# Cross-attention with softmax over the tokens: values and normalisation on 13 token tiles in place of 16 batches

## The diff under test

Up to U nothing changes: scores, softmax and weighted context still go by batches. U_hi, U_lo and the added-up probabilities are now kept for all 1,600 tokens in a row, and everything behind them (sum of weights, values, bias, residual, statistics, scale, store) goes by 13 tiles of that row: the first of 64 tokens, the other twelve of 128. A tile is worked on in the turn of the batch in which its last token lies. These are the batches 0, 1, 3, 4, 5, 7, 8, 9, 10, 12, 13, 14 and 15; for the batches 2, 6 and 11 no tile ends, so that turns 5, 9 and 14 have no values and no row work, and turns 4, 8 and 13 no sum of weights. The matmuls of the values keep 512 columns and 6 per tile. The three broadcast rows are loaded for 128 partitions in place of 100. To make room, several buffers take the place of setup buffers that are no longer read. In the unrolled tail, tiles 9 to 12 take the places of batches 12 to 15.

```diff
+    NT = -(-B * T // P)
+    HEAD = B * T - (NT - 1) * P
...
-        wq_hi = sb("wq_hi", [P, EC, E], F32R)
-        wq_lo = sb("wq_lo", [P, EC, E], F32R)
+        wq_parts = sb("wq_parts", [P, 2, EC * E], F32R)
...
-        bv_rows = sb("bv_rows", [T, E])
-        gamma_rows = sb("gamma_rows", [T, E])
-        beta_rows = sb("beta_rows", [T, E])
+        bv_rows = sb("bv_rows", [P, E])
+        gamma_rows = sb("gamma_rows", [P, E])
+        beta_rows = sb("beta_rows", [P, E])
...
-        probsum = sb("probsum", [P, 2, T])
-        U_hi = sb("U_hi", [P, 2, LC * T], F32R)
-        U_lo = sb("U_lo", [P, 2, LC * T], F32R)
-        wsum = sb("wsum", [T, 2])
-        bvw = sb("bvw", [T, 2, E])
-        resid = sb("resid", [T, 2, E])
-        y = sb("y", [T, 2, E])
-        stats = sb("stats", [T, 2, 6])
-        meanvar = sb("meanvar", [T, 2, 2])
-        vareps = sb("vareps", [T, 2])
-        rstd = sb("rstd", [T, 2])
-        centred = sb("centred", [T, 2, E])
-        scaled = sb("scaled", [T, 2, E])
-        result = sb("result", [T, 2, E])
+        probsum = sb("probsum", [P, B * T])
+        U_lo = sb("U_lo", [P, LC, B * T], F32R)
+        wsum = sb("wsum", [P, 2])
...
+        wq_hi = wq_parts[:, 0, :].rearrange("p (f e) -> p f e", e=E)
+        wq_lo = wq_parts[:, 1, :].rearrange("p (f e) -> p f e", e=E)
+        U_hi = wq_parts[:, :, 0:B * T]
+        bvw = wkT.rearrange("p c l -> p (c l)")[:, 0:2 * E].rearrange("p (q e) -> p q e", e=E)
+        y = wv_in
+        centred = wqT[:, 0:2, :]
+        scaled = wqT[:, 2:4, :]
+        x_rows = x.rearrange("b t e -> (b t) e")
+        out_rows = out.rearrange("b t e -> (b t) e")
+
+        def tile_from(j):
+            return 0 if j == 0 else HEAD + (j - 1) * P
+
+        def tile_rows(j):
+            return HEAD if j == 0 else P
+
+        def tokens(j):
+            return slice(tile_from(j), tile_from(j) + tile_rows(j))
+
+        def last_batch(j):
+            return (tile_from(j) + tile_rows(j) - 1) // T
+
+        def tile_of(b):
+
+            return next((j for j in range(NT) if last_batch(j) == b), None)
+
+        def batch_tokens(b):
+            return slice(b * T, (b + 1) * T)
...
-            def load_x(b, q):
-                sp.dma_start(x_in[:, q, :], x[b, :, :]).then_inc(x_loaded[q], 16)
+            def load_x(j):
+                sp.dma_start(x_in[0:tile_rows(j), j % 2, :], x_rows[tokens(j), :]).then_inc(x_loaded[j % 2], 16)
...
-                sp.dma_start(there[:, :], array.partition_broadcast(T)).then_inc(rows_in, 16)
+                sp.dma_start(there[:, :], array.partition_broadcast(P)).then_inc(rows_in, 16)
...
-                next_x(b - 1, (b - 1) % 2)
+                if tile_of(b - 1) is not None:
+                    next_x(tile_of(b - 1))
...
-            def weight_sum(b, q):
-                pe.wait_ge(probsum_set, b + 1)
-                if b > 0:
-                    pe.wait_ge(wsum_set, b)
-                nc.tensor.matmul(ps_w[0:T, 0:1], probsum[0:MP, q, :], ones[0:MP, 0:1], start=True, stop=True).then_inc(wsum_done, 1)
-
-            def values(b, q):
-                pe.wait_ge(Uhi_set, b + 1)
-                pe.wait_ge(Ulo_set, b + 1)
-                if not first_two(b):
-                    pe.wait_ge(y_set, b - 1)
+            def weight_sum(j):
+                pe.wait_ge(probsum_set, last_batch(j) + 1)
+                if j > 0:
+                    pe.wait_ge(wsum_set, j)
+                nc.tensor.matmul(ps_w[0:tile_rows(j), 0:1], probsum[0:MP, tokens(j)], ones[0:MP, 0:1],
+                                 start=True, stop=True).then_inc(wsum_done, 1)
+
+            def values(j):
+                q = j % 2
+                pe.wait_ge(Uhi_set, last_batch(j) + 1)
+                pe.wait_ge(Ulo_set, last_batch(j) + 1)
+                if j >= 2:
+                    pe.wait_ge(y_set, j - 1)
                 n = 0
                 for upart, vpart in ((U_hi, Wv_hi), (U_hi, Wv_lo), (U_lo, Wv_hi)):
                     for l in range(LC):
-                        last = nc.tensor.matmul(ps_Y[0:T, q, :], upart[:, q, l * T:(l + 1) * T], vpart[:, l, :],
+                        last = nc.tensor.matmul(ps_Y[0:tile_rows(j), q, :], upart[:, l, tokens(j)], vpart[:, l, :],
                                                 start=(n == 0), stop=(n == 3 * LC - 1))
                         n += 1
                 last.then_inc(Y_done, 1)
...
             def turn(b, q):
                 if exists(b):
                     scores_of(b, q)
-                if exists(b - 3):
-                    values(b - 3, 1 - q)
+                if tile_of(b - 3) is not None:
+                    values(tile_of(b - 3))
                 if exists(b - 2):
                     weighted_ctx(b - 2, q)
-                    weight_sum(b - 2, q)
+                if tile_of(b - 2) is not None:
+                    weight_sum(tile_of(b - 2))
...
-            weight_sum(B - 2, 0)
-            values(B - 3, 1)
-            values(B - 2, 0)
-            weight_sum(B - 1, 1)
+            weight_sum(NT - 2)
+            values(NT - 3)
+            values(NT - 2)
+            weight_sum(NT - 1)
...
-            pe.wait_ge(y_set, B - 2)
+            pe.wait_ge(y_set, NT - 2)
             for l in range(LC):
                 for upart, vpart in ((U_hi, Wv_hi), (U_hi, Wv_lo), (U_lo, Wv_hi)):
                     if upart is U_lo:
                         pe.wait_ge(last_Ulo_set, l + 1)
                     else:
                         pe.wait_ge(last_Uhi_set, l + 1)
-                    last = nc.tensor.matmul(ps_Y[0:T, 1, :], upart[:, 1, l * T:(l + 1) * T], vpart[:, l, :],
+                    last = nc.tensor.matmul(ps_Y[:, (NT - 1) % 2, :], upart[:, l, tokens(NT - 1)], vpart[:, l, :],
...
             def upper_U(b, q):
                 act.wait_ge(U_done, b + 1)
-                if not first_two(b):
-                    act.wait_ge(Y_done, b - 1)
-                nc.scalar.activation(U_hi[:, q, :], ps_U[:, q, 0:LC * T], ACT.Copy).then_inc(Uhi_set, 1)
...
+                nc.scalar.activation(U_hi[:, :, batch_tokens(b)],
+                                     ps_U[:, q, 0:LC * T].rearrange("p (l t) -> p l t", t=T),
+                                     ACT.Copy).then_inc(Uhi_set, 1)
+
+            def value_bias(j):
+                q, n = j % 2, tile_rows(j)
+                act.wait_ge(wsum_done, j + 1)
...
             def turn(b, q):
                 if exists(b - 3):
                     upper_U(b - 3, 1 - q)
-                    value_bias(b - 3, 1 - q)
-                if exists(b - 4):
-                    scale_rows(b - 4, q)
-                if exists(b):
-                    exponentials(b, q)
-                    if exists(b - 4):
-                        store(b - 4, q)
+                if tile_of(b - 3) is not None:
+                    value_bias(tile_of(b - 3))
+                if tile_of(b - 4) is not None:
+                    scale_rows(tile_of(b - 4))
+                exponentials(b, q)
+                if tile_of(b - 4) is not None:
+                    store(tile_of(b - 4))
...
-                nc.vector.tensor_reduce(probsum[0:MP, q, :], prob[0:MP, q, :].rearrange("p (c t) -> p t c", t=T),
+                nc.vector.tensor_reduce(probsum[0:MP, batch_tokens(b)], prob[0:MP, q, :].rearrange("p (c t) -> p t c", t=T),
...
             def lower_U(b, q):
                 dve.wait_ge(Uhi_set, b + 1)
-                nc.vector.tensor_tensor(U_lo[:, q, :], ps_U[:, q, 0:LC * T], U_hi[:, q, :].bitcast(F32),
...
+                nc.vector.tensor_tensor(U_lo[:, :, batch_tokens(b)],
+                                        ps_U[:, q, 0:LC * T].rearrange("p (l t) -> p l t", t=T),
+                                        U_hi[:, :, batch_tokens(b)].bitcast(F32), ALU.subtract).then_inc(Ulo_set, 1)
...
             def turn(b, q):
-                if exists(b - 1):
-                    normaliser(b - 1, 1 - q)
+                j = tile_of(b - 3)
+                normaliser(b - 1, 1 - q)
                 if exists(b - 3):
                     lower_U(b - 3, 1 - q)
-                if exists(b):
-                    maxima(b, q)
-                if exists(b - 3):
-                    add_residual(b - 3, 1 - q)
-                    row_stats(b - 3, 1 - q)
-                if exists(b - 1):
-                    chunk_sum(b - 1, 1 - q)
-                if exists(b - 3):
-                    centre(b - 3, 1 - q)
+                maxima(b, q)
+                if j is not None:
+                    add_residual(j)
+                    row_stats(j)
+                chunk_sum(b - 1, 1 - q)
+                if j is not None:
+                    centre(j)
...
             def turn(b, q):
-                if exists(b - 4):
-                    inverse_deviation(b - 4, q)
-                if exists(b - 3):
-                    residual(b - 3, 1 - q)
-                if exists(b - 4):
-                    finish(b - 4, q)
+                if tile_of(b - 4) is not None:
```

(204 more changed lines are left out.)

17 lines of the change are left out of this document (removed).

## What the kernel has to compute

```
q = x @ Wq + bq                      # 16 x 100 x 512
k = ctx @ Wk + bk                    # 16 x 722 x 512
v = ctx @ Wv + bv
w = softmax(q k^T / sqrt(512), over the 100 tokens)
y = w @ v + x                        # 16 x 100 x 512
out = (y - mean(y)) * rsqrt(var(y) + 1e-6) * gamma + beta
```

## Baseline

| what | value |
|---|---|
| time, median of 3 runs | 151.85 us |
| the profiled execution, time | 151.6 us |
| the profiled execution, span | 149.8 us |
| PE (matmul) busy | 138.9 us, 93% |
| PEld (weight load) busy | 130.7 us, 87% |
| DVE (VectorE) busy | 119.8 us, 80% |
| POOL (GpSimd) busy | 87.5 us, 58% |
| ACT (ScalarE) busy | 85.8 us, 57% |
| moved by DMA | 37.14 MB, 248 GB/s on average |
| chain that ended last | PE 70%, DVE 14%, POOL 6%, DMA 3% |

### Profiler output for the unedited kernel

The page is one execution under the profiler, slowest core; times in us unless marked ns, Lnnn a source line. Parts: engine busy times, 40 slices in busy tenths (PEclk is TensorE's granted clock), DMA queues, the critical chain, the costliest instruction groups (busy, mean ns, idle before and its releaser), DMA issues.

```text
span 149.8 us, 3112 instructions
## 1 busy us (share of the span) xinstructions
PE 138.9 (93%) x1070; PEld 130.7 (87%) x1070; DVE 119.8 (80%) x227; ACT 85.8 (57%) x292; POOL 87.5 (58%) x78
## 2 busy tenths in 40 slices
PE   7899999899899999999999999999999999999900
PEld 7789999798898989999998989899998989897700
DVE  0799989699777888779697978779697968777981
ACT  4468365289527937575573938475573938474410
POOL 0350049809032495866849494856749494859880
PEclk9999999999999999999999999999999999999996
DMA  4999659998065579889888989999888984653123
GB/s 136 296 352 418 275 154 285 377 293 322 25 209 198 193 285 334 288 267 306 265 263 305 267 321 280 322 257 335 263 260 284 285 308 122 241 190 114 55 69 95
DMA packets 11336, 37.14 MB, mean 248 GB/s; under 512 B 1422, under 2 KB 1934, under 8 KB 11322
## 3 DMA queue, kind: packets, MB, share of 16 engines
q1 hardware_dynamic: 9714, 34.50, 69.1%
q10 hardware_dynamic: 1608, 2.46, 4.6%
HBM read 33.68 MB, written 3.28 MB: 247 GB/s over the span
## 4 chain that ended last, share of the span: by engine, by line
PE 70%; DVE 14%; POOL 6%; DMA 3%; issue 2%; ACT 1%; SPq 1%; POOLq 1%; DVEq 0%
PE ps_U L372 27%; PE ps_S L358 26%; PE ps_Y L391 12%; DVE xu L624 6%; PE ps_U L333 3%; POOL result L810 3%; DMA wkT<-WkT 3%; DVE xT_lo L612 2%; POOL resid L800 2%; DVE wq_lo L598 2%; DVE wkq L604 1%; DVE W_lo L708 1%; PE ps_w L381 1%; POOL prob L790 1%; ACT xu_hi L483 1%
## 5 line engine op out<-in xcount | busy, mean ns | idle before, releaser
L494 ACT ACTIVATE expo<-scores,negmax 121x100 f32<-121x100 f32 x96 | 35.0, 366 | 26.6 <-DVE negmax L644 26.6
L358 PE MATMUL ps_S<-G,ctxT_in 128*121 128x100 f32 (+1 forms) x384 | 43.7, 270 | 0.6 <-DVE scores L640 0.6
L372 PEld LDWEIGHTS ps_U<-prob,ctx_in 121*128 121x128 f32 x360 | 42.4, 192 | 1.5
L358 PEld LDWEIGHTS ps_S<-G,ctxT_in 128*121 128x121 f32 (+1 forms) x384 | 41.9, 185 | 0.9 <-issue 0.9
L372 PE MATMUL ps_U<-prob,ctx_in 121*128 121x100 f32 x360 | 42.4, 274 | 0.0
L804 POOL TENSOR_TENSOR rstd<-vareps,neg_half 100x1 f32<-100x1 f32 x16 | 15.4, 960 | 27.5 <-DVE vareps L680 25.5
L790 POOL TENSOR_TENSOR prob<-expo,rinv 121x600 f32<-121x600 f32 x16 | 19.0, 1189 | 9.0 <-DVE rinv L651 9.0
L800 POOL TENSOR_TENSOR resid<-x_in,bvw 100x512 f32<-100x512 f32 x16 | 20.4, 1273 | 4.6 <-ACT bvw L511 4.4
L640 DVE TENSOR_TENSOR scores<-ps_S,c_rows 121x600 f32<-121x600 f32 x16 | 12.5, 782 | 13.2 <-issue 11.8
L657 DVE TENSOR_REDUCE probsum<-prob 121x100 f32<-121x600 f32 x16 | 19.8, 1239 | 1.0 <-POOL prob L790 0.6
L810 POOL TENSOR_TENSOR result<-scaled,beta_rows 100x512 f32<-100x512 f32 x15 | 19.3, 1291 | 0.0
(11 more groups left out here) (92 smaller groups left out, 184.1 us busy)
## 6 DMA issues: line engine op xcount, KB each, us to landing
ctx_in<-ctx SPq DMA_DIRECT2D x16, 768.0 KB, 6.4
ctxT_in<-ctxT SPq DMA_DIRECT2D x16, 722.0 KB, 6.6
xT_in<-xT SPq DMA_DIRECT2D x8, 400.0 KB, 5.9
x_in<-x SPq DMA_DIRECT2D x16, 200.0 KB
out<-result ACTq DMA_DIRECT2D x12, 200.0 KB
wqT<-WqT SPq DMA_DIRECT2D x4, 256.0 KB, 3.4
out<-result SPq DMA_DIRECT2D x3, 200.0 KB
wkT<-WkT SPq DMA_DIRECT2D x4, 128.0 KB, 3.9
```

Of the source, the lines that this page charges most:

```text
L358: last = nc.tensor.matmul(ps_scores(c)[0:rows(c), :], ctxT_in[:, q, l * M + c * MP:l * M + c * MP + rows(c)], G[:, l, bass.ds(b * T, T)], ...
L372: last = nc.tensor.matmul(ps_U[:, q, l * T:(l + 1) * T], ctx_in[0:rows(c), q, c, l * P:(l + 1) * P], prob[0:rows(c), q, c * T:(c + 1) * T] ...
L494: last = nc.scalar.activation(expo[0:MP, q, c * T:(c + 1) * T], scores[0:MP, q, c * T:(c + 1) * T], ACT.Exp, bias=negmax[0:MP, q, c:c + 1] ...
```

## Forecast, written ahead of the run

TensorE was taken as the bound; three sets of values (1.40 us each) and three sums of weights (0.09 us each), 4.5 us, less 0.2 us allowed for losses, took 151.85 us to 147.6 us, range 147.1 to 149.3 us.

## Timing with the edit

Faster: a run takes 2.5% less time than it did.

The kernel with the change takes 148.09 us (median of 4 runs, 148.08 to 148.29), the one before 151.79 us (median of 4, 151.61 to 151.87): the ratio is 0.9753, 95% interval 0.9732 to 0.9773. The profiled execution after has a span of 146.2 us, against 149.8 us.

The account below looks back on a forecast made before the run.

Parts of the forecast that it names:

- TensorE bounds the middle, and three sets of values and three sums of weights come off it, 4.5 us: In the stretch where TensorE is always busy, 3 x 1.40 us of values and 3 x 0.09 us of sums go.
- More rows cost nothing: In a set of values, a tile has six matmuls over 512 columns, as a batch has, so more rows add no time.
- In the turn behind a short one U_lo is ready some 2.3 us in, ahead of the values at 2.61 us: Behind a turn 1.4 us shorter, U_lo comes about 2.3 us in; the values want it at 2.61 us, so it just fits.
- 0.2 us for that and for the wider broadcasts: Allowance of 0.2 us in all for U_lo's wait in turns behind short ones and for the wider broadcasts.
- The tail only moves earlier: The tail has the same pieces in the same order, so it should only move earlier.
- DMA might run full, with a time near 152.6 us: Rival: full queues land context late, TensorE waits in many turns, near 152.6 us; slower by over 0.2% given 0.04.

## Review

### Why the prediction was right on the time, and where its sum was off

The kernel got faster, from 151.79 to 148.09 us, and **the main cause is TensorE time**: three sets of values fewer, each six matmuls of 512 columns that take 1.40 us on 100 rows and 1.41 us on 128, on an engine that is busy all the time in that part of the kernel. With three such sets given back to TensorE alone, and all other engines left at 13 tiles, the kernel took 152.3 us, 4.2 us more than the changed one and 0.3% more than the one before. From the scores of batch 5 to those of batch 15 it then took 67.65 us, against 67.57 us before the change. So the row work saved on VectorE, ScalarE and GpSimd was worth nothing.

The prediction forecast 147.6 us, with 147.1 to 149.3 us as its range. Its steps:

- *TensorE bounds the middle, and three sets of values and three sums of weights come off it, 4.5 us.* The mechanism is right. From the scores of batch 5 to those of batch 15 the kernel went from 67.57 to 63.46 us, 4.11 us. The term that was mis-sized is the sum of weights. Only two of the three that go lie in this stretch, and the eight that stay cost 0.14 us each on 128 rows in place of 0.09 to 0.10, some 0.35 us in all, so that a full turn takes 6.82 us in place of 6.76. The scores behind a turn without a sum took 2.53 us in place of 2.61, which gave 0.24 us back. "More rows cost nothing" held for the values, not for that small matmul.
- *In the turn behind a short one U_lo is ready some 2.3 us in, ahead of the values at 2.61 us.* Right in its order, with U_lo earlier than estimated: in the turn behind the first short one, which starts at 64.65, U_lo is ready at 66.53, 1.88 us in, because the inverse sums ran beside U_hi and not behind it, and TensorE waits for nothing in any of the three such turns.
- *0.2 us for that and for the wider broadcasts.* This step failed, at a place that the prediction had not looked at. Up to the scores of batch 5 the changed kernel loses 1.40 us. Some 1.1 us of it is one event in turn 4: a VectorE multiplication of 121 x 6 elements took 1.54 us in place of 0.17, ended 0.03 us behind GpSimd's residual, and held up U_lo and with it the values (TensorE waited 0.95 us, and the set of values behind the wait took 0.18 us longer). With the inverse sums, this multiplication and the reciprocal before it, moved ahead of the centring in that one turn, and no other change, the kernel took 146.88 us. In the kernel before, pushed into the residual by six small VectorE instructions ahead of it, the same multiplication took 1.17 us and ended 0.02 us behind the residual; that kernel took 1.7 us longer, 0.31 us of which was there before the added instructions. The remaining 0.3 us is there before turn 4 starts (0.15 us by the scores of batch 2, the rest by turn 4) and was not followed further.
- *The tail only moves earlier.* Half right. From the scores of batch 15 to the last VectorE instruction both kernels take 21.01 us. But the end behind it, which the prediction did not look at, shrank from 3.32 to 2.43 us, because the stores have 128 rows and not 100. With the last store cut to 100 rows the kernel took 148.69 us, with an end of 2.89 us, and with the last four cut 149.02 us, with an end of 3.34 us.
- *DMA might run full, with a time near 152.6 us.* It did not. In the stretch from 90 to 120 us the DMA engines were busy for 0.85 at 291 GB/s, where before it was 0.90 at 286 GB/s, and no wait of TensorE for a load appears.

So the sum is -4.11 + 1.40 + 0.00 - 0.89 = -3.60 us, the difference of the spans. Against the forecast of -4.25 us the middle gave 0.4 us less, the start lost 1.2 us more, and the end gave 0.9 us that nobody had counted. The forecast was close by luck: two missed terms of opposite sign nearly cancelled.

Two places of the Trainium skill bear on this. The page SBUF — State Buffer, section Terms, says that VectorE and GpSimd share a pair of SBUF ports, which one instruction holds to its end while the other engine is fully blocked; the ends of the two multiplications, 0.02 and 0.03 us behind the residual's, agree with that. The page DMA: Bandwidth & Descriptors, section Why a DMA increments its semaphore by 16 and not by 1, says that a DMA runs on the largest number of engines up to 16 that divides its outermost size, here the rows: 10 for 100 rows, 16 for 128. In slices of about 0.2 us the busy share of the DMA engines reached 0.6 with 100-row stores and 0.9 with 128 rows at the end of the kernel, which agrees.

One thing stays open. In turn 4 of the changed kernel the multiplication started 0.25 us ahead of the residual, by the trace, and so it did in the kernel before and in later turns of the changed one that follow a full turn (at 72.61 and 72.85, for one), where it took 0.17 us. Even 0.19 us ahead of it, in the kernel before with one small instruction put in, it took 0.17 us. With the three sets given back to TensorE it was caught at the same place, again with 1.54 us. Why there alone, the traces do not show. It is the only turn in which the inverse deviation has 64 rows and the residual 128; no run tried whether that matters.

### What to carry to other kernels

When a matmul's moving side is fixed and its other side is the number of rows, fill the 128 rows: on the bounding engine each set saved is worth its full time, here 1.41 us. Then look where VectorE multiplications of two SBUF tensors sit next to long GpSimd instructions: a tiny one that just fits between them can cost the whole length of the GpSimd instruction once anything shifts, and moving it in program order cost nothing here and gave 1.2 us. And count the rows of a store at the end of a kernel: fewer bytes on 100 rows took longer than more bytes on 128.

### What the runs showed of the hardware

- A VectorE multiplication of 0.17 us that came up 0.11 us into a GpSimd instruction of 1.26 us took 1.17 us and ended 0.02 us behind it.
- In the traces GpSimd is held in the same way, though no run tests this. GpSimd's inverse deviation (128 x 1) comes up 0.16 us behind VectorE's centring, whose two large inputs lie in SBUF. The centring takes its usual 0.74 us, and the inverse deviation 0.99 us, ending some 0.41 us behind the centring. The one time that it started 0.01 us ahead of the centring, it took 0.55 us; the centring took 0.74 us then too, and why it was not held is open.
- The last centring, by the traces, is held in its turn: it comes up while GpSimd adds beta to the tiles before, takes 1.15 us and ends 0.55 us behind the end of that work, at 142.58 against 142.03. In the kernel before it took 1.24 us and ended 0.54 us behind. The rows of the changed kernel:

```profile
138.93 0.55 POOL L838 TENSOR_TENSOR rstd<-vareps,neg_half 128x1 f32<-128x1 f32 x1 [0.19 <-DVE vareps L712]
138.94 0.74 DVE L716 SCALAR_TENSOR_TENSOR wqT<-wv_in,meanvar,gamma_rows 128x512 f32<-128x512 f32 x1
139.45 2.58 POOL L845 TENSOR_TENSOR result<-wqT,beta_rows 128x512 f32<-128x512 f32 x2
...
141.43 1.15 DVE L716 SCALAR_TENSOR_TENSOR wqT<-wv_in,meanvar,gamma_rows 128x512 f32<-128x512 f32 x1
141.99 1.00 POOL L838 TENSOR_TENSOR rstd<-vareps,neg_half 128x1 f32<-128x1 f32 x1
```

- The end of the kernel behind the last VectorE instruction took 0.46 us longer with a last store of 100 rows than with one of 128, and another 0.3 to 0.45 us was lost when the stores ahead of it had 100 rows too.
